# Recurrent layers: the channel part's update enters centred x by a product in the bank

**Profiler page.** The page is one execution under the profiler, slowest core; times in us unless marked ns, Lnnn a source line. Parts: engine busy times, 40 slices in busy tenths (PEclk is TensorE's granted clock), DMA queues, the critical chain, the costliest instruction groups (busy, mean ns, idle before and its releaser), DMA issues.

```text
span 1880.2 us, 26276 instructions
## 1 busy us (share of the span) xinstructions
PE 1599.4 (85%) x9080; PEld 751.0 (40%) x9080; DVE 1242.0 (66%) x1959; ACT 1134.8 (60%) x2002; POOL 162.0 (9%) x116
## 2 busy tenths in 40 slices
PE   3899898797799997589989789699998789788978
PEld 1333333264454542233333236344553236433543
DVE  7899994585555426699999468545543659434943
ACT  4777775365577764477777536467776347434743
POOL 0000000371000000000000057000000002000200
PEclk8999998899899998899999889989999899999999
DMA  4000000000000002000000000000000000100000
GB/s 158 1 19 1 19 1 0 1 2 1 1 1 1 1 19 108 1 1 19 19 0 1 1 1 3 1 1 1 1 1 23 23 23 2 46 24 1 2 1 23
DMA packets 7766, 25.82 MB, mean 14 GB/s; under 512 B 848, under 2 KB 1104, under 8 KB 6992
## 3 DMA queue, kind: packets, MB, share of 16 engines
q1 hardware_dynamic: 7632, 24.07, 3.5%
HBM read 18.83 MB, written 4.19 MB: 12 GB/s over the span
## 4 chain that ended last, share of the span: by engine, by line
PE 57%; DVE 16%; issue 13%; ACT 9%; POOL 3%; DMA 0%; DVEq 0%; ACTq 0%; POOLq 0%; SPq 0%
PE banks_lower L410 7%; PE banks_upper L1110 7%; PE banks_upper L295 5%; PE banks_upper L410 4%; PE banks_upper L965 3%; PE banks_lower L290 3%; ACT b_rs L305 2%; DVE b_m L545 2%; PE banks_upper L766 2%; PE banks_lower L753 2%; ACT b_rs L308 2%; PE banks_lower L1126 2%; PE banks_upper L967 2%; PE banks_lower L1479 2%; PE banks_lower L1487 2%
## 5 line engine op out<-in xcount | busy, mean ns | idle before, releaser
L410 PE MATMUL banks_lower<-b_m,layer_weights 128*128 128x512 f32 x512 | 259.5, 637 | 79.3 <-DVE b_m L545 61.4
L1187 ACT ACTIVATE b_vs<-banks_upper 128x512 f32<-128x512 f32 x256 | 139.5, 600 | 106.6 <-PE banks_upper L967 106.3
L410 PEld LDWEIGHTS banks_lower<-b_m,layer_weights 128*128 128x128 f32 x512 | 96.1, 196 | 222.3 <-DVE b_m L545 98.6
L300 ACT ACTIVATE b_sq<-banks_lower 128x512 f32<-128x512 f32 x144 | 83.2, 594 | 167.5 <-PE banks_lower L290 150.1
L295 PE MATMUL banks_upper<-b_sq,wts 128*128 128x512 f32 x288 | 148.2, 638 | 12.9 <-ACT b_sq L300 12.8
L290 PE MATMUL banks_lower<-x,wts 128*128 128x512 f32 x224 | 118.4, 655 | 38.2 <-DVE x L1405 14.1
L1110 PE MATMUL banks_upper<-b_vs,b_m 128*64 128x512 f32 x512 | 138.6, 617 | 0.5
L305 ACT ACTIVATE b_rs<-banks_upper,wts 128x512 f32<-128x512 f32 x144 | 97.9, 691 | 41.6 <-PE banks_upper L295 41.4
L545 DVE SCALAR_TENSOR_TENSOR b_m<-b_sq,layer_weights,b_hp 128x512 f32<-128x512 f32 x160 | 110.0, 745 | 0.0
L863 POOL TENSOR_TENSOR b_m<-b_m,b_sq 128x512 f32<-128x512 f32 x8 | 9.9, 1278 | 1016.8 <-DVE b_sq L898 1016.8
L295 PEld LDWEIGHTS banks_upper<-b_sq,wts 128*128 128x128 f32 x288 | 49.7, 199 | 110.1 <-ACT b_sq L300 96.4
(11 more groups left out here) (296 smaller groups left out, 3516.0 us busy)
## 6 DMA issues: line engine op xcount, KB each, us to landing
layer_weights<-layer_w SPq DMA_DIRECT2D x8, 836.5 KB, 5.8
context<-ctxT SPq DMA_DIRECT2D x4, 1024.0 KB, 9.7
wts<-w SPq DMA_DIRECT2D x1, 2300.0 KB, 14.0
x_in<-xT SPq DMA_DIRECT2D x8, 256.0 KB, 6.5
outT<-x SPq DMA_DIRECT2D x8, 256.0 KB, 2.0
kept<-x_in SPq DMA_DIRECT2D x4, 256.0 KB, 2.0
residual<-x SPq DMA_DIRECT2D x4, 256.0 KB, 2.3
b_kp<-x SPq DMA_DIRECT2D x4, 256.0 KB, 2.8
```

What stands on the lines that cost most here:

```text
L300: nc.scalar.activation(flat("sq", g), A(g), ACT.Square).then_inc(squared, 1)
L410: return nc.tensor.matmul(out, lwt[l % 2][:, LW[name]:LW[name] + P], rhs, start=start, stop=stop)
L1187: nc.scalar.activation(h_(n), banks[4 + n % 3][:, :], ACT.Gelu).then_inc(gelu_done, 1)
```

**Starting point.**

- time, median of 3 (lowest to highest): 1887.22 us (1883.09 to 1891.79)
- the profiled execution: its time, its span: 1882.02 us, 1880.2 us
- TensorE matmul busy: 1599.4 us (85%)
- VectorE busy: 1242.0 us (66%)
- ScalarE busy: 1134.8 us (60%)
- mean granted TensorE clock, share of full speed: 0.942

**Computes.**

```python
for l in range(n_layer):
    h = layer_norm(x, ln1_w[l])
    prev = time_shift(h)
    ...
    x = x + jnp.einsum('btc,oc->bto', r * wkv, tm_o_w[l])
    h = layer_norm(x, ln2_w[l])
    prev = time_shift(h)
    kk = jnp.einsum('btc,fc->btf', h * cm_mix_k[l] + prev * (1 - cm_mix_k[l]), cm_k_w[l])
    vv = jnp.einsum('btf,of->bto', jnp.square(jax.nn.relu(kk)), cm_v_w[l])
    rr = jax.nn.sigmoid(jnp.einsum('btc,oc->bto', h * cm_mix_r[l] + prev * (1 - cm_mix_r[l]), cm_r_w[l]))
    x = x + rr * vv
return layer_norm(x, lnf_w)

def layer_norm(x, w):
    mu = jnp.mean(x, axis=-1, keepdims=True)
    var = jnp.mean(jnp.square(x - mu), axis=-1, keepdims=True)
    return (x - mu) * jax.lax.rsqrt(var + EPS) * w
```

**Change tried.** For the coming chunks of layers 1 to 3, VectorE no longer adds the update to x. TensorE centres x as soon as the channel part's gate is there, and leaves the bank open; it does this ahead of the centring for the time part's chunks. After both it multiplies the update by the centring matrix and adds that in the bank. ScalarE squares the result as before, then copies it back to x, and goes on to the inverse deviation. The last layer keeps the addition. The loads of the weights of layers 2 and 3 are released by another semaphore.

```diff
--- before.py
+++ after.py
@@ -90,7 +90,7 @@
 
 def staggered_channels():
 
-    return [n for n in staggered(False) if n[0].startswith("cm")]
+    return [n for n in staggered(False) if n[0] == f"cm{LAYERS - 1}"]
 
 
 def chunked(*names):
@@ -108,6 +108,7 @@
 
 SHIFTED = [chunked("ln1", "lns"), chunked("ln2")]
 DIFFED = [staggered(True)]
+COPIED = [[n for n in staggered(True) if n[0] != "tm0"]]
 
 
 def position(passes, i, name, g):
@@ -351,7 +352,7 @@
                     sp.dma_start(wts[:, CENTERED_COLS:], w_dram[:, CENTERED_COLS:]).then_inc(wts_loaded, 16)
                 sp.dma_start(cx[:, :], ctxT[:, i * HTOK:(i + 1) * HTOK]).then_inc(ctx_loaded, 16)
                 for k in range(2):
-                    sp.wait_ge(x_ready, ev(i, f"cm{k}", G - 1))
+                    sp.wait_ge(centered, cn(i, f"tm{k + 1}", G - 1))
                     sp.dma_start(lwt[k][:, :], lw_dram[:, (k + 2) * LCOLS:(k + 3) * LCOLS]).then_inc(lw_loaded[k], 16)
 
                 if i == 0:
@@ -459,11 +460,22 @@
                 pe.wait_ge(relud, per_hidden(i, cl, g, HJ - 1))
                 mm(A(g), cl, "cr", flat("m1", g)).then_inc(recept2, 1)
             down(3)
-            for g in times:
+            tn, coming = upcoming(s)
+            if tn:
+                for g in coming:
+                    pe.wait_ge(rr_gate, per_layer(i, cl, g))
+                    nc.tensor.matmul(A(g), W("center"), x_(g), start=True, stop=False)
+            for g in times:
+                if tl:
+                    pe.wait_ge(x_copied, position(COPIED, i, f"tm{tl}", g))
                 pe.wait_ge(r_gate, per_layer(i, tl, g))
                 nc.tensor.matmul(A(g), W("center"), x_(g), start=True, stop=False)
-            tn, coming = upcoming(s)
-            center_tensor(pe, i, f"tm{tn}", f"cm{tn - 1}" if tn else "load", coming)
+            if tn:
+                for g in coming:
+                    pe.wait_ge(cm_prod, per_layer(i, cl, g))
+                    nc.tensor.matmul(A(g), W("center"), flat("sq", g), start=False, stop=True).then_inc(centered, 1)
+            else:
+                center_tensor(pe, i, f"tm{tn}", "load", coming)
             variance_tensor(pe, i, f"tm{tn}", coming)
             for g in times:
                 pe.wait_ge(gated, per_layer(i, tl, g))
@@ -536,6 +548,9 @@
             tn, coming = upcoming(s)
             decay_scalar(act, i, tn, coming)
             square_scalar(act, i, f"tm{tn}", coming)
+            if tn:
+                for g in coming:
+                    nc.scalar.activation(x_(g), A(g), ACT.Copy).then_inc(x_copied, 1)
             rstd_scalar(act, i, f"tm{tn}", coming)
 
         def par(l, name):
@@ -627,10 +642,11 @@
                 dve.wait_ge(ffn_out, per_layer(i, cl, g))
                 dve.wait_ge(rr_gate, per_layer(i, cl, g))
                 nc.vector.tensor_tensor(flat("sq", g), B(g), flat("m2", g), ALU.mult).then_inc(cm_prod, 1)
-            for g in channels:
-                dve.wait_ge(cm_prod, per_layer(i, cl, g))
-                dve.wait_ge(x_copied, per_layer(i, cl, g))
-                nc.vector.tensor_tensor(x_(g), x_(g), flat("sq", g), ALU.add).then_inc(x_ready, 1)
+            if cl == LAYERS - 1:
+                for g in channels:
+                    dve.wait_ge(cm_prod, per_layer(i, cl, g))
+                    dve.wait_ge(x_copied, position(COPIED, i, f"cm{cl}", g))
+                    nc.vector.tensor_tensor(x_(g), x_(g), flat("sq", g), ALU.add).then_inc(x_ready, 1)
             for g in times:
                 nc.vector.tensor_tensor(flat("m0", g), flat("E", g), B(g), ALU.mult).then_inc(bv_done, 1)
             for g in times:
```

**After the run.** New time over old: 1.0125, so slower.

The changed kernel takes 1909.62 us (median of four executions, 1908.98 to 1910.81) against 1885.15 us before (four executions, 1882.85 to 1891.79). The ratio is 1.0125, 95% interval 1.0097 to 1.0153: slower by 24.5 us.

What follows compares the result with a forecast made beforehand. The norm's path, not the almost full VectorE (33.73 of 36 us), was taken to set the slot ends. Six ends at 2.1 us and six at 1.4 us gave 21 us, taken as 19: 1906 us, range 1889 to 1917.

Steps and rivals of the forecast that it cites:

- The square comes 1.7 us later behind three pairs of products: At a slot's end, TensorE's three product pairs instead of two delay the square 1.7 us, about 1.0 at odd ends.
- The copies add 0.4 us before Ln: At each changed slot end, ScalarE's two copies (1.1 us) add about 0.4 us beyond the wait for the mean.
- The rest of the slot shifts by as much as the first norm: After the slot's end, the channel chunks' squares queue behind the Exps on ScalarE, so they and the rest shift too.
- Even slot ends cost 2.1 us and odd ones 1.4 us, as TensorE stands idle 0.71 us at an odd one: Twelve slot ends: six at 2.1 us, six at 1.4 us, early centring filling TensorE's 0.71 us gate wait at odd ends.
- VectorE's 1.2 us gain nothing: At each changed slot end, VectorE, spared two nearly hidden additions, comes free 1.2 us earlier and only waits.

**Why the kernel became slower, and where the prediction held.**

The main cause is the extra pair of centring products on TensorE at the end of each of the twelve changed slots. With that pair alone left out (and with it x, so that only the time counts), the changed kernel took 1886.11 us, 0.9994 of the kernel before, against 1909.62 us with it. With that pair alone added, the kernel before took 1901.10 us against 1887.21 us. It costs in two ways: it delays the square at the end of each slot (0.70 us a slot at full clock), and it makes TensorE's stretches at the half clock ("dips", granted clock 0.50) dearer, 1.08 us each where they cost 0.74. The changed kernel also had more dips, 10 in the twelve slots where the kernel before had 4. That the pair brings them is not shown: with the pair alone there were 6, and without it, but with the rest of the change, 6 as well.

- **The square comes 1.7 us later behind three pairs of products.** Right for the slot end that the prediction read, that of the slot from 161 to 197 us: the time from VectorE's product of the channel gate to the square went from 3.43 to 5.14 us, 1.71 more. At a slot end at full clock it is 0.74 us (3.81 to 4.55), where the prediction had 1.0.
- **The copies add 0.4 us before Ln.** Too large. Put into the kernel before by themselves they cost 0.18 us in a slot at full clock and nothing in a slot with a dip; the time was 1888.64 us, 1.0013 of the kernel before. In company of the pair they cost 0.23 us in both, which with the pair's 0.70 us makes the 0.93 us that a slot at full clock lost.
- **The rest of the slot shifts by as much as the first norm.** Only in part. In the same slot the coming chunks' norm came 1.80 us later after the gate product, the channel chunks' norm, which the next products wait for, 1.26 us. Before, the time chunks' output products had waited 0.94 us for VectorE there; now TensorE comes to them later, and that wait is gone. It is gone as well with the two additions put back on VectorE, so it is TensorE's own delay that runs in it, and no gain from VectorE.
- **Even slot ends cost 2.1 us and odd ones 1.4 us, as TensorE stands idle 0.71 us at an odd one.** This is the step that failed. The two slot ends that were read differ by the clock, not by parity. The rows below this list show an odd and an even slot of the kernel before, at the first centring products. The even slot at 114.94 ran at full clock and has the 0.71 us of idle time; the odd one at 79.38 had a dip and has none, like the one from 161 to 197 us, as TensorE came late. Of twelve slots four had a dip, not six. With the shifts measured, 0.93 us at full clock and 37.04 - 35.77 = 1.27 us with a dip, the sum at unchanged dips would be 8 x 0.93 + 4 x 1.27 = 12.5 us, not 21.
- **The clock was not in the sum.** Six slots more have a dip, at 1.08 us each, 6.5 us; with them it is the 19.0 us that the twelve slots lost. That the forecast of 19 us for these slots came out is luck: a term too large met a term left out.
- **VectorE's 1.2 us gain nothing.** Right with the third pair in place. With two additions put back on VectorE the slots stayed at 35.95 and 37.04 us, and the kernel took 1904.65 us, not the 1924 us that an engine setting the pace would give. VectorE was busy 33 of 35 us in a slot and yet was not what the slot's end waited for. It is not so without the pair: there the spared additions were worth 0.46 us in a slot with a dip (35.32 us, and 35.78 us with the additions), as TensorE then waits for VectorE.
- **The time.** 1906 us was forecast, 19 us over the 1887.22 us then on record, and 1909.62 us measured, 24.5 us over a median of 1885.15 us. Twelve slots explain 19.0 of the 24.5 us; the 5.5 us outside them are within the spread of the executions of the kernel before, 8 us, and their cause stays open.

The rows of the kernel before that tell parity from clock, at 79.38 an odd slot with a dip, at 114.94 an even slot at full clock:

```profile
79.38 1.88 PE L464 MATMUL banks_lower<-x,wts 128*128 128x512 f32 x4
...
114.94 1.98 PE L464 MATMUL banks_lower<-x,wts 128*128 128x512 f32 x4 [0.71 <-ACT b_m L534]
```

Whether the clock is a cause of its own was tested by turning TensorE's order, so that the third pair stood off the square's path. The slot at full clock fell from 35.96 to 35.20 us, yet the kernel took 1905.00 and 1907.01 us in two sets of four executions. In the execution of 1907.12 us all six slots of one half have a dip, and the twelve slots lost 14.0 us, so there the dips took most of the gain back; in one of 1897.24 us they lost 5.6 us. What decides in which slots a dip falls was not settled. In the kernel before and the changed one TensorE's wait of 2.1 to 2.9 us for VectorE stood ahead of the same products in slots with a dip and in slots without.

**What to carry to other kernels.**

Taking work from the busiest engine of a stage, here VectorE in the recurrent layers, pays only where something waits for that work; its two additions were hidden behind TensorE's products, and their replacement stood in front of the next step. Before a slot is taken as typical, look at the granted clock of several: two slots that look like odd and even may be one with a dip and one without. And slack behind a dip is worth more than its length, as it hides the dip. The same dip cost 1.08 us with the third pair of products and 0.74 us without it; with neither the third pair nor VectorE's two additions it cost 0.04 us.

**What the runs showed that was not expected.**

- The reordered kernel has one execution of 1897 us and others of 1905 to 1909 us, and of the 9.9 us between the two that were profiled 8.5 us lie in the twelve slots, as dips: mean clock 0.939 in the one and 0.925 to 0.931 in the others, with slots of 36.28 and of 37.57 us.
- The number of dips in the twelve slots moves with things that leave TensorE's list of instructions as it is: 10 in the changed kernel, 7 with two more additions on VectorE. One profile of each can't tell the program's part in this from that of the execution.
